# Edges packed without padding between buckets, with a table of pairs of chunk and bucket

## The edit

The edges are packed with no padding between buckets: 392 chunks in place of 416. A chunk can now hold edges of several buckets, so the hop runs over 416 pairs of chunk and bucket, in order. VectorE derives two small tables, which TensorE reads into registers: where a pair's chunk lies in the ring, and how many chunks must have come. ScalarE waits for each gather in order and counts it in one semaphore. Keys are stored whole, and TensorE spreads keys and weights from chunks to pairs by a product with a 0/1 matrix; an edge outside the pair's bucket has a low key that matches no column. The ring has 36 places in `W`, where the second expert weights `W2` were; these are loaded after hop 0, and `x` during hop 0.

```diff
-NCH = 416
+CHUNKS = 392
+PAIRS = CHUNKS + NB - 1
-HT = NCH // GU
+HT = PAIRS // GU
+RING = 36
+GS = 8
...
 # SyncE
             for e in range(E8):
                 sp.dma_start(W13[...], w13_0[...]).then_inc(weights_loaded, 16)
-                sp.dma_start(W2[...], w2_0[...]).then_inc(weights_loaded, 16)
...
+            sp.wait_ge(hops_mm[0], 1)
+            load_x(X)
             sp.wait_ge(ranked[1], 1)
             sp.dma_start(kept_t, kept).then_inc(kept_stored, 16)
             sp.wait_ge(kept_stored, 16)
-            sp.wait_ge(hops_added[0], NCH)
-            load_x(X)
+            sp.wait_ge(hops_added[0], PAIRS)
+            for e in range(E8):
+                sp.dma_start(W2[...], w2_0[...]).then_inc(weights_loaded, 16)
...
 # GpSimd
-                for q in range(NCH):
-                    if q % 4 == 0:
-                        after(pool, hops_mm[h], q + 4 - GU)
-                    pool.indirect_dma_start(rows[:, q % GU, :], None, tables[h],
-                                            bass.IndirectOffsetOnAxis(ap=edges[:, q:q + 1], axis=0)
-                                            ).then_inc(row_gathered[q % GU], 16)
+                for c in range(CHUNKS):
+                    if c % 2 == 0:
+                        after(pool, arrived[h], c + 2 - GS)
+                        after(pool, hops_mm[h], c + 1 - RING + NB)
+                    pool.indirect_dma_start(rows[:, c % RING, :], None, tables[h],
+                                            bass.IndirectOffsetOnAxis(ap=edges[:, c:c + 1], axis=0)
+                                            ).then_inc(row_gathered[c % GS], 16)
...
 # TensorE
+            def spread(k):
+                takes, turned = spread_in[k]
+                parts = (key_c[0], wgt_c) if k == 0 else (key_c[1],)
+                pe.wait_ge(chunks_ready, k + 1)
+                for n, part in enumerate(parts):
+                    for b in range(4):
+                        last = nc.tensor.transpose(ps[0:XB, 5 + n, b * P:(b + 1) * P], part[:, b * XB:(b + 1) * XB], ident[:, :])
+                    last.then_inc(turned_chunks, 1)
+                pe.wait_ge(takes_ready, k + 1)
+                for n in range(len(parts)):
+                    pe.wait_ge(turned_copied, 2 * k + n + 1)
+                    for b in range(4):
+                        last = nc.tensor.matmul(ps[:, (4, 7)[n], 0:PAIRS], turned[0:XB, n, b, :], takes[0:XB, b, :],
+                                                start=(b == 0), stop=(b == 3))
+                    last.then_inc(spread_mm, 1)
...
                         q = GU * i + g
-                        pe.wait_ge(row_gathered[g], i * 16 + (16 * HT * h + 16))
+                        if g % 8 == 0:
+                            at = in_registers(ON_PE, ring_at[k], q, 8, (RING - 1) * C)
+                            come = dues_in_registers(ON_PE, due[k], q)
+                        pe.wait_ge(arrived[h], come[g % 8])
                         pe.wait_ge(hops_oh[h], q + 1)
                         after(pe, hops_added[h], q - 3)
-                        nc.tensor.matmul(ps[:, g % 4, 0:C], oh[:, g % 4, :], rows[:, g, :],
+                        nc.tensor.matmul(ps[:, g % 4, 0:C], oh[:, g % 4, :], W[:, bass.ds(at[g % 8] + hop_base[h], C)],
                                          start=True, stop=True).then_inc(hops_mm[h], 1)
...
 # ScalarE
+            def report(h):
+                def turn(i):
+                    for g in range(GS):
+                        act.wait_ge(row_gathered[g], i * 16 + (16 * (CHUNKS // GS) * h + 16))
+                        act.sem_inc(arrived[h], 1)
+                turns(act, CHUNKS // GS, turn)
...
 # VectorE
-            padded_ends(NB, 7)
+            padded_ends(NB, 0)
...
+            pair_tables(0, 0)
...
-            ch(V.scalar_tensor_tensor(low_s[0][:, :], back0[:, :, 0], -1.0, ps[:, 0, 0:NCH], ALU.add, ALU.add), wait=False)
-            ch(V.scalar_tensor_tensor(idx_s[0][:, :], back0[:, :, 1], float(MID), ps[:, 1, 0:NCH], ALU.add, ALU.add), wait=False)
...
-            V.tensor_tensor(wgt_s[:, :], wgt_s[:, :], ps[:, 2, 0:NCH], ALU.add).then_inc(sort_ready[0], 1)
-            dve.wait_ge(sort_ready[0], 1)
+            V.scalar_tensor_tensor(idx_s[0][:, :], back0[:, :, 1], float(MID), ps[:, 1, 0:CHUNKS], ALU.add, ALU.add).then_inc(sort_ready[0], 1)
+            ch(V.scalar_tensor_tensor(key_c[0], back0[:, :, 0], float(MID), ps[:, 0, 0:CHUNKS], ALU.add, ALU.add), wait=False)
...
+            V.tensor_tensor(wgt_c, wgt_c, ps[:, 2, 0:CHUNKS], ALU.add).then_inc(chunks_ready, 1)
+            takes(0)
             dve.wait_ge(sorted_zeroed, 32)
             V.memset(A[:, :], 0.0).then_inc(hop_start[0], 1)
             dve.wait_ge(hop_start[0], 1)
+            lows(0)
...
-            dve.wait_ge(kept_stored, 16)
```

More of the change, by code:

```diff
@@ L8 @@
 I32 = mybir.dt.int32
+U16 = mybir.dt.uint16
 ALU = mybir.AluOpType
@@ L22 @@
 PADKEY = NT * P
-NCH = 416
+CHUNKS = 392
+PAIRS = CHUNKS + NB - 1
 RANK_AT = 6
 GU = 16
-HT = NCH // GU
+HT = PAIRS // GU
+RING = 36
+GS = 8
+XB = 98
 CP = 152
-SLOTS = P * NCH
+SLOTS = P * CHUNKS
 MID = 1600
@@ L139, in gnn_moe_program @@
         ones = sb("ones", [P, P])
-        iota_h = sb("iota_h", [P, NCH], FP16)
+        iota_h = sb("iota_h", [P, PAIRS], FP16)
         pcol = sb("pcol", [P, 1])
[L142 to L145, removed]
+        low_s = [sb("low0", [P, PAIRS]), sb("low1", [P, PAIRS])]
+        idx_s = [sb("idx0", [P, CHUNKS], I32), sb("idx1", [P, CHUNKS], I32)]
+        wgt_s = sb("wgt_s", [P, PAIRS])
+        goff_sb = sb("goff_sb", [97, PAIRS + 2], U16)
         goff = [goff_sb[0:1, :], goff_sb[32:33, :]]
+        ring_at = [goff_sb[64:65, 0:PAIRS], goff_sb[96:97, 0:PAIRS]]
+        due_sb = sb("due_sb", [33, PAIRS], U16)
+        due = [due_sb[0:1, :], due_sb[32:33, :]]
+        bucket_of = sb("bucket_of", [P, PAIRS], FP16)
+        chunk_of = sb("chunk_of", [P, PAIRS], FP16)
+        consts = sb("consts", [P, 6])
+        block_rows, tail = consts[:, 0:4], consts[:, 4:6]
         dinv = sb("dinv", [P, NT])
@@ L167, in earr @@
             return X[:, k * EC:(k + 1) * EC]
-        key_f, low_f, oth_f, wh_f, wm_f, wl_f, lane_f, chunk_f, pos_f, t1_f, t2_f = [earr(k) for k in range(11)]
+        key_f, val_f, oth_f, wh_f, wm_f, wl_f, lane_f, chunk_f, pos_f, t1_f, t2_f = [earr(k) for k in range(11)]
         key_i, oth_i, t1_i, t2_i = [earr(k).bitcast(I32) for k in range(11, 15)]
@@ L173, in gnn_moe_program @@
         words0 = X[:, 11 * EC:11 * EC + 3 * CP].rearrange("p (t w) -> p t w", w=3)
[L174 to L178, removed]
+        back0 = X[:, 0:3 * CHUNKS].rearrange("p (t w) -> p t w", w=3)
+        behind0 = X[0:NB - 1, 6 * EC:6 * EC + PAIRS]
+        HOP0 = E8 * 2 * 2 * H0
+        kept = W[:, HOP0 + RING * C + 4 * P:HOP0 + RING * C + 4 * P + 4 * EC]
         words1 = kept[:, 0:2 * EC].rearrange("p (t w) -> p t w", w=2)
@@ L182, in gnn_moe_program @@
         ta1, tb1, pos1 = [S[:, k * EC:(k + 1) * EC] for k in range(3)]
-        behind1 = S[0:NB, 0:NCH]
-        oc = A[:, 0:SU * NCH // 2].bitcast(BF16).rearrange("p (s n) -> p s n", s=SU)
-        LO = SU * NCH // 2
+        behind1 = S[0:NB - 1, 0:PAIRS]
+        oc = A[:, 0:SU * CHUNKS // 2].bitcast(BF16).rearrange("p (s n) -> p s n", s=SU)
+        LO = SU * CHUNKS // 2
         Lh = A[:, LO:LO + SU * 2 * 64].bitcast(FP16).rearrange("p (s k n) -> p s k n", s=SU, k=2)
@@ L191, in gnn_moe_program @@
         tile_oh = S[:, DU * 64:DU * 64 + DU * NT // 2].bitcast(BF16).rearrange("p (s n) -> p s n", s=DU)
-        ZW = NCH // 4
+        ZW = CHUNKS // 4
         zero = A[:, NT * C - ZW:NT * C]
@@ L222, in gnn_moe_program, with spread_space @@
         br_s = wslice(E8)
-        rows1 = wslice(GU * C)
+        HOP1 = o
+        rows1 = wslice(RING * C)
         oh1 = wslice(4 * P)
-        rows0 = X[:, 0:GU * C]
-        oh0 = X[:, GU * C:GU * C + 4 * P]
-        hop_rows = [r.rearrange("p (g c) -> p g c", g=GU) for r in (rows0, rows1, rows1)]
+        rows0 = W[:, HOP0:HOP0 + RING * C]
+        oh0 = W[:, HOP0 + RING * C:HOP0 + RING * C + 4 * P]
+        hop_base = (HOP0, HOP1, HOP1)
+        hop_rows = [r.rearrange("p (g c) -> p g c", g=RING) for r in (rows0, rows1, rows1)]
         hop_oh = [r.rearrange("p (g c) -> p g c", g=4) for r in (oh0, oh1, oh1)]
+        def spread_space(area, at):
+            takes = area[:, at:at + 4 * PAIRS].rearrange("p (k j) -> p k j", k=4)
+            turned = area[:, at + 4 * PAIRS:at + 4 * PAIRS + 8 * P].rearrange("p (n k l) -> p n k l", n=2, k=4)
+            return takes, turned
+        spread_in = [spread_space(X, 1664), spread_space(W, 0)]
+        key_c = [X[:, 4352:4352 + CHUNKS], S[:, 512:512 + CHUNKS]]
+        wgt_c = X[:, 4744:4744 + CHUNKS]
         PA = 3072 + 2 * H0
@@ L253, in gnn_moe_program @@
         key1A = keptA[:, 3 * EC:4 * EC]
-        back1 = A[:, 5000:5000 + 2 * NCH].rearrange("p (t w) -> p t w", w=2)
+        back1 = A[:, 5000:5000 + 2 * CHUNKS].rearrange("p (t w) -> p t w", w=2)
```

(140 more changed lines are left out.)

24 lines of the change are left out of this document (12 added, 12 removed).

## What the kernel has to compute

```python
x = x + _L0_gnn_ref(_layernorm(x), L0_gnn_weight, edge_weight, src, dst)   # hop 0
x = x + _L0_ffn_ref(...)            # 8 experts, two for each node
x = x + _L1_gnn_ref(_layernorm(x), edge_index, L1_gnn_W, L1_gnn_b)         # hops 1 and 2
x = x + _L1_ffn_ref(...)            # 8 experts, two for each node

# hop 0: edge_row = src, edge_col = dst
support = x @ weight
msgs = support[edge_col] * edge_val[:, None]
out = relu(segment_sum(msgs, edge_row, num_segments=3125))

# hops 1 and 2: row = src, col = dst, each with all nodes as self loops
msg = h[row] * norm[:, None]
h_new = segment_sum(msg, col, num_segments=3125)
```

## The kernel as it stood

| | |
|---|---|
| median of 3 runs | 3135.91 us (3135.08 to 3139.95) |
| the profiled execution's own time | 3137.29 us |
| its span in the trace | 3135.2 us |
| TensorE (PE) busy | 2419.1 us, 77% |
| VectorE (DVE) busy | 1630.6 us, 52% |
| GpSimd (POOL) busy | 1973.0 us, 63% |
| ScalarE (ACT) busy | 552.6 us, 18% |
| mean granted TensorE clock | 0.72 of full speed |
| chain of waits, share of the span by engine | POOL 42%, PE 26%, issue 15%, DMA 8%, DVE 7% |

### Its profile

The page is one execution under the profiler, slowest core; times in us unless marked ns, Lnnn a source line. Parts: engine busy times, 40 slices in busy tenths (PEclk is TensorE's granted clock), DMA queues, the critical chain, the costliest instruction groups (busy, mean ns, idle before and its releaser), DMA issues.

```text
span 3135.2 us, 39399 instructions
## 1 busy us (share of the span) xinstructions
PE 2419.1 (77%) x7856; PEld 1353.6 (43%) x7857; DVE 1630.6 (52%) x4727; ACT 552.6 (18%) x1636; POOL 1973.0 (63%) x2015
## 2 busy tenths in 40 slices
PE   2999687778746999999248877786989888559990
PEld 1555334333344666666123333332334333446660
DVE  8799667776463222322355555454554554742223
ACT  5999000000011222222000000000000000424440
POOL 0774677777657777777657777775777777002216
PEclk9999655656558999999655566655555555659995
DMA  2600333333520111111344444544333334111114
GB/s 78 258 1 1 106 106 102 102 102 114 102 85 19 28 27 28 29 28 29 89 118 131 119 131 119 171 102 119 104 105 105 105 105 100 23 38 61 62 55 130
DMA packets 139432, 269.31 MB, mean 86 GB/s; under 512 B 47937, under 2 KB 86902, under 8 KB 137590
## 3 DMA queue, kind: packets, MB, share of 16 engines
q0 software_dynamic: 87680, 192.65, 22.8%
q1 hardware_dynamic: 51414, 75.76, 6.9%
q10 hardware_dynamic: 288, 0.40, 0.0%
HBM read 231.25 MB, written 37.42 MB: 86 GB/s over the span
## 4 chain that ended last, share of the span: by engine, by line
POOL 42%; PE 26%; issue 15%; DMA 8%; DVE 7%; ACT 1%; DVEq 1%; POOLq 0%; ACTq 0%; SPq 0%
POOL W L502 18%; POOL sorted_t L510 13%; PE ps L640 8%; PE ps L627 7%; POOL X L502 6%; DMA W<-u_t,idx 4%; PE ps L700 4%; PE ps L684 3%; POOL A L533 3%; POOL A L520 2%; DMA X<-support_t,idx 2%; PE ps L568 2%; PE ps L670 1%; DVE A L1086 1%; PE ps L578 1%
## 5 line engine op out<-in xcount | busy, mean ns | idle before, releaser
L640 PE MATMUL ps<-W 128*128 128x256 f32 x1664 | 889.5, 647 | 279.1 <-DMA W<-u_t,idx 183.4
L502 POOL DMA_INDIRECT W<-u_t,idx x832 | 789.0, 948 | 301.0 <-issue 241.4
L1086 DVE TENSOR_TENSOR A<-A,ps 128x256 f32 x1248 | 525.1, 421 | 587.1 <-PE ps L640 580.7
L640 PEld LDWEIGHTS ps<-W 128*128 128x128 f32 x1664 | 396.7, 291 | 771.5 <-DVE W L1079 348.1
L640 PE MATMUL ps<-X 128*128 128x256 f32 x832 | 419.6, 633 | 122.8 <-DVE X L1077 68.6
L510 POOL DMA_INDIRECT sorted_t<-A x392 | 417.4, 1065 | 152.9 <-issue 119.1
L502 POOL DMA_INDIRECT X<-support_t,idx x416 | 400.6, 963 | 168.7 <-issue 119.8
L640 PEld LDWEIGHTS ps<-X 128*128 128x128 f32 x832 | 202.4, 290 | 339.6 <-DVE X L1077 159.1
L520 POOL DMA_INDIRECT A<-xn_t,token_of x112 | 112.6, 1005 | 336.7 <-PE ps L663 183.3
L700 PE MATMUL ps<-W,A 128*128 x1120 | 282.7, 396 | 7.3 <-issue 5.3
L1079 DVE TENSOR_SCALAR W<-iota_f,low 128x128 f32<-128x128 f32 x832 | 245.0, 295 | 72.2 <-PE ps L640 40.5
(11 more groups left out here) (219 smaller groups left out, 1938.9 us busy)
## 6 DMA issues: line engine op xcount, KB each, us to landing
y_t<-A SPq DMA_DIRECT2D x112, 128.0 KB, 1.7
W<-u_t,idx POOLq DMA_INDIRECT x832, 2.8
W<-in_L_ffn_w_dram SPq DMA_DIRECT2D x8, 1364.0 KB
W<-in_L_ffn_W_dram SPq DMA_DIRECT2D x16, 512.0 KB, 5.1
X<-support_t,idx POOLq DMA_INDIRECT x416, 2.7
xn_t<-A SPq DMA_DIRECT2D x26, 256.0 KB, 2.2
u_t<-A SPq DMA_DIRECT2D x4, 1664.0 KB, 6.9
sorted_t<-A POOLq DMA_INDIRECT x392, 2.1
```

Of the source, the lines that this page charges most:

```text
L502: pool.indirect_dma_start(rows[:, q % GU, :], None, tables[h], bass.IndirectOffsetOnAxis(ap=edges[:, q:q + 1], axis=0)).then_inc(row_gathe ...
L640: nc.tensor.matmul(ps[:, g % 4, 0:C], oh[:, g % 4, :], rows[:, g, :], start=True, stop=True).then_inc(hops_mm[h], 1)
L1086: V.tensor_tensor(a, a, ps[:, g % 4, 0:C], ALU.add).then_inc(hops_added[h], 1)
```

## A guess before measuring

GpSimd's issuing of gathers was to set the hops' pace, TensorE close behind. Terms of -75 - 7 + 7 gave -75 us, taken as -85 if the clock rises often: 3050 us, between 3012 and 3105.

## Timing with the edit

Run time went up by 15.0%.

The kernel after takes 3608.34 us (3605.47 to 3610.40, four runs) beside 3135.64 us before: 1.1503 times as long, with a 95% interval from 1.1484 to 1.1523. That is 473 us more, where 86 us less were forecast.

A forecast was written before the change was run, and what follows sets the result against it.

The forecast's parts named there:

- It also loads sixteen register values for every eight products now: TensorE in the hops: sixteen register values loaded per eight products, named with no time of its own in the sum.
- 1.18 us for a product: TensorE in the hops: each of 416 products may come at most 1.18 us after the last to keep up.
- A product said to take 0.79 us at the higher clock level and 1.23 at the lower: TensorE in the hops: 1.23 us per chunk at the lower clock level, 0.79 us at the higher, both expected to alternate.
- the 512 us a hop: TensorE in each hop: 416 products at 1.23 us would need 512 us at the lower clock level alone.
- GpSimd needs 490 us, 30 us less: GpSimd in each hop: 24 fewer gathers, so 392 at 1.25 us take 490 us, 30 us less.
- A hop of about 500 us for its gathers, and 6 us to its end.: Each hop: gathers about 500 us, 20 us less; end 6 us, 5 us less; 75 us saved over all hops.
- The way to the slower side: TensorE in the hops: register loads and waits keep its clock low, 1.35 us a product, 562 us a hop; slower 0.11.
- The 6.65 us wait for x goes: After hop 0: the 6.65 us wait disappears as x loads during the hop; second weights' load hidden by the statistics.
- Plus 2 us before hop 0: Before hop 0: spreading keys and weights overlaps clearing A, node indices are ready earlier; put at plus 2 us.

## Review

### Why the prediction was wrong

**The main cause: TensorE's queue stands still while it loads and checks the register values.** For every eight pairs of chunk and bucket the queue spends 2.09 us on the load of eight ring places, 2.09 us on that of eight due counts and about 2.3 us on eight range checks, 6.5 us in all, in which TensorE computes nothing; eight products take 6.4 us more. In the last two hops a group of eight takes 12.8 us on average, where eight gathers had set 10.0 us before. The three hops came to 760, 665 and 665 us in place of 537, 531 and 530, and the kernel to 3608.34 us in place of 3135.64. With the loads and checks taken away from TensorE (its loops written out, the mapping of pairs to chunks made up) and the rest of the change kept, the kernel took 3020.36 us. With the checks alone taken away it took 3231.31, with 32-bit tables 3270.91.

Point by point, by what the prediction had said:

- **"It also loads sixteen register values for every eight products now": the step that failed.** It was named, and left without a price in the sum. Its size decided the result. TensorE was said to have 1.18 us for a product and to need 0.79 to 1.23; with 6.5 / 8 = 0.8 us of pause on top of 6.4 / 8 = 0.8 it needs 1.6. The kernel before does show what such loads cost: its VectorE loads eight 32-bit offsets for every eight chunks in 0.60 us, and its TensorE a single value in the expert layers in 0.30. Two loads at 0.6 us would have added 0.15 us to a product, so that by the prediction's own figures it took 0.94 to 1.38 us of the 1.18; that was enough to doubt the forecast, though not to get 473 us. That 16-bit loads take 2.09 us, and a checked value 0.28 us more, nothing in the trace of the kernel before showed.
- **A product said to take 0.79 us at the higher clock level and 1.23 at the lower: misread.** The eight products in 6.35 us, from 1763.88 us in the kernel before, ran at a granted clock of 0.50, the lower of TensorE's two levels (1.2 of 2.4 GHz), until 1769.13, and their products began 0.85 us apart there. The ten in 12.31 us ran at 0.50 too; there most products' weights waited some 0.7 us for VectorE's one-hot matrix. So the rows differ in what the products waited for, and not in the clock, and the 512 us a hop that TensorE was said to need at the lower level were too many. This error alone would have made the forecast too slow, not too fast.
- **"GpSimd needs 490 us, 30 us less": right once TensorE keeps up.** Without the loads the gathers of hops 1 and 2 ran from first to last begin in 490.3 and 489.0 us. With them GpSimd waits for TensorE, 542.5 us in all.
- **"A hop of about 500 us for its gathers, and 6 us to its end."** Without loads, whole hops took 503, 497 and 496 us, with 5.6 to 6.6 us after the last gather's begin. With them the end of each hop is 52 us. The packing lets GpSimd issue its last gather when some thirty pairs are still to be multiplied; a slow TensorE then works those off alone.
- **The way to the slower side: right in its place, wrong in its mechanism.** It had loads and waits keep the clock low, at 1.35 us a product (a size that no row shows), and 3230 us. The clock was higher, not lower: from 1815 to 2115 us, in hop 1 of either kernel, the mean granted clock was 0.62 before and 0.69 after, and the eight products between two pauses ran in 6.4 us, most of it at the lower level (0.50 from 1950.38 to 1955.70 us). The time went into the pauses themselves.
- **"The 6.65 us wait for x goes": it did, and nearly nothing was won.** From the last addition of hop 0 to the first gather of hop 1 it is 741.7 us before and 741.1 after. The reload of the sorted words was issued 12.7 us after the first step behind the hop in both kernels, but with the second expert weights' loads issued ahead of it GpSimd's placing, which waits for it, began 20.4 us after that step, 17.2 before. Where the other 3 us went was not followed.
- **"Plus 2 us before hop 0": it was 17 us less.** The change also moves a short reciprocal and product ahead of the ranking; TensorE's projection, which waits for them, starts at 47.0 us in place of 62.0, and the sort's products behind it end at 298.8 in place of 313.1. I had not read that move in the diff as anything. This was read from the traces and tried in no run; the gain is in the 3608 us too.

Hop 0 lost 223 us and the others 134 for the same pause, because in hop 0 VectorE's ranking work makes TensorE wait another 2.2 us in most groups (43 waits, 73.9 us), and the two add up: 14.9 us a group. This part was read from the trace alone.

The Trainium skill's page "DMA: Bandwidth & Descriptors", section "Latency and other measured facts", gives a floor of about 600 ns for a `tensor_load`. The loads here do not agree with a floor, and the measurements decide: one value took 0.30 us, eight 32-bit values 0.60 us on VectorE and 0.76 on TensorE, eight 16-bit values 2.09 us on TensorE.

The Trainium skill's page "Trainium Architecture — The Big Picture", section "Inside one NeuronCore", says that each engine has an instruction stream of its own and that engines meet only through semaphores. The trace agrees: while TensorE's stream loads and checks, from 1956.4 to 1963.1 us, GpSimd goes on issuing gathers until 1961.96. Within TensorE's own stream loads, checks and products come one after the other, 6.5 and 6.4 us in turn.

### What to carry to other kernels

Before giving an engine's queue loads of register values, price them by the loads that the trace already shows (in the listing of a source line; the page counts them as idle), add the range checks, and hold the sum against the idle time that this engine has for each unit of work: here 6.5 us for eight products, against the 10.0 us of eight gathers less the 6.4 us of the products themselves, which is 3.6 us. An engine that is second to the bottleneck has only that margin, and a change that relieves the bottleneck shrinks it further (here to 8 x 1.18 = 9.4 us less 6.4). Where an idle time follows a burst of fixed length, look at the queue's own instructions before believing the releaser named on the page.

### What the runs showed of the hardware

- A load of eight 16-bit values into registers took 2.09 us on TensorE's queue (1.92 when added to the kernel before) and 1.83 on VectorE's, one of eight 32-bit values 0.76 and 0.60. But the 32-bit due counts of hop 0, whose table begins 418 words (8 bytes over a multiple of 32) further along than one, in another partition, whose loads took 0.76 us, took 2.11. The slow kind grows with the number of values: on VectorE two 16-bit values took 0.51 us and eight 1.83, two 32-bit values 0.55 and eight 0.60. Whether the width of a value or its address makes the slow load was not tried.
- A range check of a loaded value cost TensorE's queue about 0.28 us. Taking 1248 of them out saved 377 us: some 340 in shorter pauses, 0.27 us a check, and most of the rest in products at a higher granted clock.
